# A layer with attention and experts: output products in float32, context and rows loaded ahead, 32 attention units written out

## What was changed

The output products are made once, in float32, with neither context nor `W_out` split. The context tiles of the first batch are loaded in units 19 to 26, each tile into a place of its own, those of the second batch after the loop, as the places of `probs` come free. Rows of `x` and of the base are four deep; the sums of tiles 0 and 1 are made in unit 30. The gathered expert rows go straight to their place. The 32 units are written out, without the loop, without stand-in units before and after, and without the zeros stored for these. The last denominator is taken after tile 1 instead of tile 3.

```diff
-LATE = 4
+LATE = 2
...
 # SyncE
-            with sp.Fori(0, UNITS // UN) as it:
-                for lu in range(UN):
...
+            for lu in range(UNITS):
...
+                if lu == UNITS // 2 + 2:
+                    for t in range(4):
+                        load_rows(t)
+                if UNITS // 2 + 3 <= lu < UNITS // 2 + 3 + TB:
+                    load_ctx(lu - UNITS // 2 - 3)
+                if lu + 2 < UNITS:
+                    store_max(lu + 2)
+                if lu:
+                    store_ctx(lu - 1)
+            for t in range(TB, TB + QT):
+                load_ctx(t)
+            for t in range(4, 4 + QT):
+                load_rows(t)
+            store_ctx(UNITS - 1)
+            for t in range(TB + QT, NT):
+                load_ctx(t)
+                load_rows(t - QT)
+            for t in range(NT - QT, NT):
+                load_rows(t)
...
 # GpSimd
-            pool.wait_ge(f_y, NF - 2)
-            nc.gpsimd.memset(probs[:, 6:8, :, :], 1.0).then_inc(t_set, 1)
-            nc.gpsimd.memset(acc[:, 1, :, :, :], 1.0).then_inc(t_set, 1)
...
+                            pool.indirect_dma_start(y_pick[:, t, pick, :], None, yd,
+                                                    bass.IndirectOffsetOnAxis(ap=pos[:, pick, t:t + 1], axis=0)).then_inc(o_y[t % 4], 16)
-            for t in range(NT):
-                pool.wait_ge(o_hi, t + 1)
-                nc.gpsimd.tensor_tensor(ct_lo[:, t % 4, :, :], ct[:, t % 4, :, :], ct_hi[:, t % 4, :, :].bitcast(F32),
-                                        ALU.subtract).then_inc(o_lo, 1)
...
 # ScalarE
-                nc.scalar.activation(ct_hi[:, t % 4, :, :], ct[:, t % 4, :, :], ACT.Copy).then_inc(o_hi, 1)
...
 # VectorE
+            for lu in range(UNITS):
+                for kt in range(8):
+                    if lu + 2 < UNITS:
+                        reduce(lu + 2, kt)
+                    if kt == 4 and lu:
+                        invert(lu - 1)
+                    if kt == 6 and lu:
+                        spread(lu - 1)
+                if lu + 2 < UNITS:
+                    negmax(lu + 2)
+                if lu:
+                    normalise(lu - 1)
+                if lu == UNITS - 2:
+                    route_weights()
+                    dve.wait_ge(s_bias, 16)
+                    rows_sum(0)
+                    rows_sum(1)
-            V.tensor_copy(wo_hi, wo).then_inc(o_whi, 1)
...
-            V.tensor_tensor(wo_lo, wo, wo_hi.bitcast(F32), ALU.subtract).then_inc(o_wlo, 1)
...
 # TensorE
-            weighted(None, -1, 7, True, False)
-            with pe.Fori(0, UNITS // UN) as it:
-                for lu in range(UN):
...
+            for lu in range(UNITS):
+                for kt in range(8):
+                    scores(lu, kt)
+                    if lu + 2 < UNITS:
+                        fill_pair(lu + 2, kt)
+                    if kt:
+                        weighted(lu, kt - 1)
+                    elif lu:
+                        weighted(lu - 1, 7)
+                    for name in misc_of(lu, kt):
+                        misc(lu, name)
+            weighted(UNITS - 1, 7)
...
-                    for j, (a, b) in enumerate([(ct_hi, wo_hi), (ct_hi, wo_lo), (ct_lo, wo_hi)]):
-                        last = mm(bank[h][:, 0:D], a[:, t % 4, c, :], b[:, c, :],
-                                  start=c == 0 and j == 0, stop=c == PAIRS - 1 and j == 2)
+                    last = mm(bank[h][:, 0:D], ct[t][:, c, :], wo[:, c, :], start=c == 0, stop=c == PAIRS - 1)
```

More of the change, by code:

```diff
@@ L39 @@
 UNITS = GROUPS * 2 * (L // QH)
-UN = 16
 EPS = 1e-5
@@ L116, in build @@
         KT = KT4[:, 0, :, :]
-        y_stage.append(KT_raw[:, 1, :, :].rearrange("p a b -> p (a b)"))
+        ct_at = [big[:, o:o + 8 * P] for o in (23552, 24576, 25600, 26624, 13312, 14336)]
+        ct_at += [KT_raw[:, 1, g, :] for g in range(2)] + [big[:, kt * 8 * P:(kt + 1) * 8 * P] for kt in range(8)]
+        ct = [a.rearrange("p (c q) -> p c q", c=8) for a in ct_at]
         QT_raw, QTs = sb_both("QT", [P, 4, QH])
@@ L224, in build @@
         t_cst = [sem(f"t_ctx_stored{i}") for i in range(2)]
[L225 to L228, removed]
         o_w = sem("o_w_in")
-        o_in = [sem(f"o_tile_in{i}") for i in range(2)]
-        o_ct = [sem(f"o_ctx_in{i}") for i in range(4)]
+        o_in = [sem(f"o_tile_in{i}") for i in range(4)]
+        o_ct = [sem(f"o_ctx_in{i}") for i in range(NT)]
         o_y = [sem(f"o_rows_picked{i}") for i in range(4)]
@@ L241, in build, with misc_index, q_ready @@
         BODY = []
-        for lu in range(UN):
[L243 to L258, removed]
+        for lu in range(UNITS):
+            names = {0: ["K0"], 1: ["K1"]}.get(lu % 4, []) if lu // 4 + 1 < GROUPS else []
+            names += ["T1"] * (lu + 3 < UNITS) + ["DEN"] * (lu > 0)
+            BODY += [(lu, n) for n in sorted(names, key=lambda n: SLOT[n])]
+        MISC = PRO + BODY + [(UNITS, "DEN")]
+        def misc_index(lu, name):
+            return MISC.index((lu, name))
         def misc_of(lu, slot):
             return [n for l, n in BODY if l == lu and SLOT[n] == slot]
-        def at(it, lu, per, plus=0):
-            return per * lu + plus if it is None else it * (UN * per) + (per * lu + plus)
+        def q_ready(v):
+            return {0: 4, 1: 5}[v] if v < 2 else misc_index(v - 3, "T1") + 1
+        ADDS = [1, 1, 2, 2, 3, 4, 5, 6]
         YS_ALL = [16 + 16 * ((NF + 1 - h) // 2) for h in range(2)]
@@ L274, in base_part @@
             return raw[:, low], w[:, third], w[:, low]
-        fills = [[(lu, j) for j in range(16)] for lu in (-2, -1)]
+        fills = [[(v, j) for j in range(16)] for v in range(2)]
         items = PRO[:4] + fills[0] + PRO[4:] + fills[1]
@@ L402, in load_max, with store_ctx, load_ctx, load_rows @@
                                  md[v % 2, e * QT:(e + 1) * QT, :].rearrange("(o t) p -> o (t p)", o=1)).then_inc(t_mx[v % 2], 16)
-            store_max(None, -2)
+            def store_ctx(u):
+                sp.wait_ge(t_nrm, u + 1)
+                sp.dma_start(cd[u * P:(u + 1) * P, :], ctx_nrm[:, u % 2, :]).then_inc(t_cst[u % 2], 16)
+            xo = x.rearrange("b (t p) d -> (b t) p d", p=P)
+            def load_ctx(t):
+                b, tb = divmod(t, TB)
+                half, q0 = divmod(tb, QT)
+                units = (b + 1) * UNITS // 2 - 1 + half
+                sp.wait_ge(t_cst[0], 16 + 16 * ((units + 1) // 2))
+                sp.wait_ge(t_cst[1], 16 + 16 * (units // 2))
+                if b:
+                    sp.wait_ge(t_pv, 8 * (UNITS - 1) + tb + 1)
+                    sp.wait_ge(t_add, 6 * (UNITS - 1) + ADDS[tb])
+                src = cd[P * b * 16:P * (b + 1) * 16, :].rearrange("(c s p) q -> s p c q", s=2, p=P)
+                sp.dma_start(ct[t], src[half, :, :, q0 * P:(q0 + 1) * P]).then_inc(o_ct[t], 16)
+            def load_rows(t):
+                if t >= 4:
+                    sp.wait_ge(o_done, t - 3)
+                sp.dma_start(fx[:, t % 4, :], xo[t]).then_inc(o_in[t % 4], 16)
+                sp.dma_start(fy[:, t % 4, :], yd[t * P:(t + 1) * P, :]).then_inc(o_in[t % 4], 16)
+            store_max(0)
             for n in (NF - 4, NF - 3, NF - 2, NF - 1):
@@ L408, in _ @@
                 sp.wait_ge(f_ys[h], YS_ALL[h])
-            load_max(None, -2)
-            store_max(None, -1)
+            load_max(0)
+            store_max(1)
             sp.dma_start(wo, w_out.rearrange("(c p) d -> p c d", p=P)).then_inc(o_w, 16)
-            with sp.Fori(0, UNITS // UN) as it:
-                for lu in range(UN):
[L415 to L451, removed]
@@ L453, in load_rows @@
-            def load_rows(t):
-                if t >= 2:
-                    sp.wait_ge(o_done, t - 1)
-                sp.dma_start(fx[:, t % 2, :], xo[t]).then_inc(o_in[t % 2], 16)
-                sp.dma_start(fy[:, t % 2, :], yd[t * P:(t + 1) * P, :]).then_inc(o_in[t % 2], 16)
-            for t in range(NT + 2):
-                if t < NT:
-                    load_ctx(t)
-                if t >= 2:
-                    load_rows(t - 2)
+            for lu in range(UNITS):
+                if lu + 4 < UNITS:
+                    sp.wait_ge(t_misc, misc_index(lu - 3, "T1") + 1)
+                    load_q(lu + 4)
+                if lu + 1 < UNITS:
+                    load_max(lu + 1)
+                g = lu // 4 + 1
+                if lu % 4 == 0 and g < GROUPS:
+                    if lu:
+                        sp.wait_ge(t_pv, 8 * lu)
+                    load_v(g)
+                if lu % 4 == 2 and g + 1 < GROUPS:
+                    sp.wait_ge(t_misc, misc_index(lu - 1, "K1") + 1)
+                    load_k(g + 1)
+                if lu == UNITS // 2 + 2:
[7 more added lines that the diff above has]
+                    store_ctx(lu - 1)
@@ L580, in _ @@
-            for t in range(NT):
-                pool.wait_ge(o_hi, t + 1)
```

(124 more changed lines are left out.)

242 lines of the change are left out of this document (75 added, 167 removed).

## What the kernel has to compute

```python
xn = layernorm(x)                                     # x: 2 x 1024 x 256, float32
qkv = xn @ W_attn                                     # 16 query heads of 16, 4 key heads, 4 value heads of 64
q, k = rope(q), rope(k)
probs = softmax(einsum("bkgqd,bkld->bkgql", q, k) / 4)   # 1024 x 1024 for each of 2 x 16 heads
ctx = einsum("bkgql,bkle->bkgqe", probs, v)           # 16 heads of 64: 1024 wide
attn = ctx @ W_out + b_out                            # W_out: 1024 x 256
ffn = silu_mul(xn @ base_gate_up) @ base_down + (two of eight experts, by weight)
out = x + attn + ffn
```

## The kernel as it stood

| | before |
|---|---|
| time, median of 3 | 1032.27 us |
| the three times | 1032.32, 1032.27, 1029.63 us |
| the profiled execution's own time | 1029.38 us |
| its span | 1027.4 us |
| PE busy (matmul) | 912.4 us, 89% |
| PE weight loads busy | 497.8 us, 48% |
| VectorE busy | 696.0 us, 68% |
| ScalarE busy | 460.9 us, 45% |
| GpSimd busy | 670.8 us, 65% |
| mean granted TensorE clock | 0.962 |

### Its profile

One profiled execution on the slowest core, in us unless ns is written; L12 is line 12 of the kernel. 1 busy time (PEld: TensorE's weight loads), 2 busy tenths in 40 slices (PEclk: granted clock), 3 DMA queues, 4 the chain that ended last, 5 costly groups with the idle time before them and its releaser, 6 DMA issues.

```text
span 1027.4 us, 17993 instructions
## 1 busy us (share of the span) xinstructions
PE 912.4 (89%) x5026; PEld 497.8 (48%) x5027; DVE 696.0 (68%) x1020; ACT 460.9 (45%) x749; POOL 670.8 (65%) x373
## 2 busy tenths in 40 slices
PE   4866599699989999799999999989999999993776
PEld 2545488588778777433333333323333333331776
DVE  5848765344545666477777777858778778775867
ACT  2541122122223222366666666656666666663221
POOL 2548347304533000299999999979999999996533
PEclk9898799899999999999999999999999999997988
DMA  6798445233361112212223122221222321225464
GB/s 214 220 260 295 127 163 181 90 112 105 110 174 52 42 41 58 78 32 73 59 52 101 53 52 57 73 80 48 56 59 64 92 68 32 62 68 158 146 205 133
DMA packets 143252, 106.50 MB, mean 104 GB/s; under 512 B 38916, under 2 KB 133124, under 8 KB 142664
## 3 DMA queue, kind: packets, MB, share of 16 engines
q1 hardware_dynamic: 127080, 75.80, 25.5%
q0 software_dynamic: 4736, 14.68, 4.3%
q10 hardware_dynamic: 11360, 15.08, 4.3%
HBM read 57.42 MB, written 42.08 MB: 97 GB/s over the span
## 4 chain that ended last, share of the span: by engine, by line
PE 67%; DVE 9%; DMA 8%; issue 6%; POOL 4%; ACT 3%; SPq 2%; ACTq 0%; POOLq 0%; DVEq 0%
PE ps L1311 25%; PE ps_s L1303 10%; PE ps L1191 7%; PE ps_f L1170 7%; PE ps_f L1294 5%; PE ps L1268 3%; POOL xd L520 3%; PE ps_s L1170 3%; DMA wrk<-yd 2%; PE ps L1261 2%; ACT r_eq L751 2%; DMA xt_in<-xd 2%; DVE wrk L1095 2%; PE ps_f L1177 2%; DMA kd<-wrk 2%
## 5 line engine op out<-in xcount | busy, mean ns | idle before, releaser
L995 DVE TENSOR_REDUCE mpart<-ps_f 128x2 f32<-128x1024 f32 x256 | 309.2, 1218 | 126.3 <-PE ps_f L1294 113.0
L746 ACT ACTIVATE big<-ps_s 128x1024 f32<-128x1024 f32 x256 | 261.7, 1022 | 133.1 <-PE ps_s L1303 132.4
L564 POOL TENSOR_TENSOR big<-big 128x1024 f32<-128x1024 f32 x128 | 298.8, 2375 | 0.5
L1311 PE MATMUL ps<-big,mid 128*64 128x512 f32 x1032 | 280.3, 619 | 5.4 <-ACT r_eq L751 1.4
L574 POOL TENSOR_TENSOR big<-big 128x1024 f32<-128x1024 f32 x64 | 151.4, 2366 | 25.7 <-ACT big L746 24.9
L1303 PE MATMUL ps_s<-QT_r,KT_r 64*128 64x512 f32 x512 | 128.1, 497 | 5.6 <-issue 2.4
L1303 PEld LDWEIGHTS ps_s<-QT_r,KT_r 64*128 64x128 f32 x512 | 47.9, 183 | 174.8 <-ACT big L746 132.0
L1294 PE MATMUL ps_f<-KT_r,QT_r 64*128 64x512 f32 x512 | 101.9, 394 | 0.0
L1311 PEld LDWEIGHTS ps<-big,mid 128*64 128x64 f32 x1032 | 51.4, 135 | 103.0 <-issue 86.1
L1370 PE MATMUL ps_s<-big_r 128*128 128x256 f32 x384 | 55.7, 312 | 33.5 <-DVE wrk L1100 18.0
L1170 PE MATMUL ps_f<-big_r,xT_hi 128*128 x232 | 76.9, 412 | 0.0
(11 more groups left out here) (163 smaller groups left out, 1450.4 us busy)
## 6 DMA issues: line engine op xcount, KB each, us to landing
mid<-qd SPq DMA_DIRECT2D x36, 256.0 KB, 2.9
cd<-big SPq DMA_DIRECT2D x33, 256.0 KB, 2.1
qd<-wrk SPq DMA_DIRECT2D x16, 512.0 KB, 3.3
big<-cd SPq DMA_DIRECT2D x16, 512.0 KB, 5.7
yd<-wrk SPq DMA_DIRECT2D x55, 128.0 KB, 1.7
mid<-kd SPq DMA_DIRECT2D x20, 256.0 KB, 3.7
xt_in<-xd SPq DMA_DIRECT2D x39, 128.0 KB, 2.1
big<-L_ffn_expert_gate_up ACTq DMA_DIRECT2D x4, 1024.0 KB, 8.9
```

Of the source, the lines that this page charges most:

```text
L564: nc.gpsimd.tensor_tensor(o, o, probs[:, kt, :, :], ALU.add).then_inc(t_add, 1)
L746: nc.scalar.activation(probs[:, kt, :, :], ps_s[:, :].rearrange("p (h q) -> p h q", h=2), ACT.Exp, scale=SCALE).then_inc(t_e, 1)
L995: V.tensor_reduce(mpart[:, lu % 2, 4 * qt:4 * qt + 4].rearrange("p (e k) -> p e k", k=2)[:, :, kc], ps_f[kc][:, :].rearrange("p (e k) -> p ...
L1311: last = mm(ps_ctx[e * DV:(e + 1) * DV, :], v_nat[:, g2, kt, :], probs[:, kt, e, :], start=start, stop=stop)
```

## Timing with the edit

Faster: a run takes 4.1% less time than it did.

The changed kernel took 988.81 us (median of 4, 987.72 to 989.79), before 1031.43 us (median of 4): a ratio of 0.9589, 95% interval 0.957 to 0.9607, 42.6 us faster. The profiled execution took 988.92 us, with a span of 987.1 us, 40.3 us shorter than before. It had been forecast at 993 us, between 980 and 1008.

The account below looks back on a forecast made before the run. TensorE was to bind the output stage at 65.5 us. Attention's end, 933.0 - 3.5 - 5 - 2 + 3 = 925.5, gave a span of 991 and a time of 993 us, range 980 to 1008.

Parts of the forecast that it names:

- The output stage would be bound by TensorE, and take 65.5 us: Output stage after attention: TensorE binds it; 16 tiles 61 us, late denominator 1, last add and store 3.5; 65.5 instead of 94.
- a bound worked out from the value products: Output products: 1.03 us per full float32 product of 512 columns, so at most 4.1 us a tile; 3.8 likelier.
- GpSimd would slow VectorE in the output stage: Output stage before the change: VectorE is slowed, its bias add taking 1206 ns; the change takes GpSimd's work out.
- The row sums of two output tiles, made by VectorE in unit 30, would cost 3 us: Attention unit 30: row sums run against GpSimd and may hold up the next denominator; 3 us lost.
- The turn of the loop costs 3.5 us: Attention loop: its turn cost TensorE 2.45 + 1.05 us of issue, 3.5 us saved by writing the units out.
- Leaving out the stand-in first passes of the last two units gives 5 us: Last two attention units: 2 x 16 products left out, 6.4 us, counted as 5 because GpSimd needs six 2.4 us sums per unit.
- Leaving out the stand-ins ahead of unit 0 gives 2 us: Ahead of attention's first unit: dropping the stand-in work there gives 2 us.
- The way to slower, code fetched once instead of looped: Attention units written out: every second unit loses 3.5 us, 16 times, giving 1049 us; chance of slower 0.03.

## Looking back

### Why the prediction was right, and where it missed

The kernel became 42.6 us faster because its output stage shrank from 94.4 to 59.6 us of the profiled span. That is the main cause, 34.8 of 40.3 us; 18.8 of these come with the split alone taken out, as TensorE's idle time before its output products falls from 33.5 to 13.0 us. The direction, the main cause and the range were right; of the terms around it several were wrong, and they partly cancelled. Differences from the changed kernel's 988.81 us below are between two series, good to some 3 us.

**The output stage would be bound by TensorE, and take 65.5 us.** Right in mechanism: TensorE is never idle before an output product after the change, and was for 33.5 us before. A tile was put at 3.8 us, under a bound worked out from the value products, and takes 3.45; with the end, 59.6 us. (Eight value records in 2.11 us give 1.06 us a step and a bound of 4.2 us; the forecast wrote 1.03 and 4.1, which changes nothing.) Float32 products are no gain to TensorE by themselves: 48 split products, two tiles, run in 5.99 us where nothing holds them up, 3.0 us a tile, the eight in float32 in 3.45, both at a granted clock of 1.00, and its busy time in the stage stayed at 56 us (55.7 before). What went is the waiting. With the split alone taken out of the kernel before, the stage fell by 18.8 us and the time by 17.7. The other 16.0 us came with the rest of the change, the loads ahead and the end of the stand-in unit above all; 11.6 of them are TensorE's one wait for the first context. How these 16 divide between the first tile's load, the rows four deep and the tail is read from traces and was not isolated: loading the first batch's context late in the changed kernel cost 4.3 us, and issuing it 4.5 us sooner in the kernel before without the split bought 1.4 us of the wait and no gain that is clear of the noise.

**GpSimd would slow VectorE in the output stage.** Right: 1206 ns for a bias add before, 425 ns with the split gone, 1219 ns with one GpSimd subtraction a tile, whose result nobody reads, put into the changed kernel, which cost 6.2 us. The slowed additions of the kernel before last up to 2.5 us, beside subtractions of 2.47 us. The Trainium skill, in "SBUF — State Buffer", section "SBUF: two separate sides", says that GpSimd and a VectorE instruction with two inputs in SBUF or in a two-port mode take a shared pair of ports as an exclusive lock for the whole instruction. The 2.5 us beside 2.47 us agree with it.

**The row sums of two output tiles, made by VectorE in unit 30, would cost 3 us.** This is the step that failed. The path was named rightly (a late denominator), the size was not: 10.7 us. The 3 us stood without a working; they are little more than one GpSimd sum of 2.4 us. In the attention units GpSimd makes its sums in rows of up to six without a pause, and one small operation on 128 x 16 values lasted 11.25 us, to the end of such a row, and the first row sum 5.50 us. With the sums made behind the last unit, attention ended 10.9 us sooner and the kernel took 978.75 us, 10.1 less. The lock for the whole instruction, of which the Trainium skill's section "SBUF: two separate sides" speaks, would let VectorE in at the end of one sum; here it was kept out over several, and the measurement decides.

The trace before had one operation of this kind, right behind its last unit. VectorE's copy of `W_out` for the split ran 4.20 us, to 938.09, while GpSimd's last two sums ended at 934.7 and 937.0. VectorE's subtraction of the same size took 2.29 us, so by an estimate from that row the copy was kept out past the end of the first sum. Its additions in the output stage, with 2.5 us at most, did not show this.

```profile
932.36 4.64 POOL L564 TENSOR_TENSOR big<-big 128x1024 f32<-128x1024 f32 x2
...
933.89 4.20 DVE L1079 CAST big_r<-wrk 128x2048 fp32r<-128x2048 f32 x1 [0.32 <-DVE big L1032]
```

**The turn of the loop costs 3.5 us.** Right in kind, a third too small: between the context copies of units 15 and 16 stand 19.87 us before and 15.17 us after, so 4.7 us. The Trainium skill, in "Runtime: NRT & Kernel Launch", section "Instruction fetch mechanics", says that a taken branch whose target is outside of the current window forces a fetch before execution goes on. TensorE's gaps of 2.45 and 1.05 us at the turn, labelled issue, agree with that, and no run here shows the fetch itself.

```profile
664.22 0.60 ACT L751 ACTIVATE r_eq<-ps 128x512 f32<-128x512 f32 x1 [0.50 <-PE ps L1311]
684.09 0.60 ACT L751 ACTIVATE r_eq<-ps 128x512 f32<-128x512 f32 x1 [2.37 <-PE ps L1311]
```

```profile
657.25 0.60 ACT L681 ACTIVATE r_eq<-ps 128x512 f32<-128x512 f32 x1 [0.22 <-PE ps L1257]
672.42 0.60 ACT L681 ACTIVATE r_eq<-ps 128x512 f32<-128x512 f32 x1 [0.22 <-PE ps L1257]
```

(The first fence is the timeline of the kernel before at the loop's turn, the second that of the kernel after at the same units.)

**Leaving out the stand-in first passes of the last two units gives 5 us.** Units 29 and 30 took 28.16 us after and 31.40 before, 3.2 us less; with unit 31, which took 14.1 us against 14.4 where the row sums stood behind it, it is 3.6. The forecast capped the gain by GpSimd's six sums, but in unit 29 and most of unit 30 TensorE never waits for GpSimd. By the trace the chain of scores and exponentials caps it: a step without a first pass takes 1.61 or 1.62 us against 1.67 with one, and its scores start 0.05 us after the exponential before them has ended.

```profile
896.99 1.02 ACT L706 ACTIVATE big<-ps_s 128x1024 f32<-128x1024 f32 x1
...
898.06 0.50 PE L1245 MATMUL ps_s<-QT_r,KT_r 64*128 64x512 f32 x2
...
898.60 1.02 ACT L706 ACTIVATE big<-ps_s 128x1024 f32<-128x1024 f32 x1
...
899.68 0.49 PE L1245 MATMUL ps_s<-QT_r,KT_r 64*128 64x512 f32 x2
```

Some 1.8 of the 3.2 us came from something else that went with the stand-in units, the small products that prepared their queries and keys: three steps with such a product took 2.42, 2.25 and 2.26 us before, and without it 1.87, 1.67 and 1.62 after.

**Leaving out the stand-ins ahead of unit 0 gives 2 us.** Attention began 4.5 us sooner, and for another reason: 3.7 us were gained at 177 us, at the first expert tile, which had waited for a scatter that ran beside the storing of 2 MB of zeros. With these zeros put back into the changed kernel it took 993.19 us, 4.4 more. The forecast gave these stores no price. The other 0.8 us were not traced.

**Not forecast: the ordinary units became shorter.** Of the 12.6 us between units 1 and 31, 4.7 are the loop's turn and 3.2 units 29 and 30; some 4.7 us remain for 27 ordinary units, 0.17 us each. Steps of the same form stand 1.69 us apart before and 1.67 after. The units before wait against values worked out from the loop's counter, those after against constants; that this is the cause was not tried.

**The way to slower, code fetched once instead of looped.** The forecast gave it 1049 us. It did not happen: TensorE has no gap of this kind in the units written out.

Put together: the forecast had attention end at 925.5 and the span at 991, measured were 927.5 and 987.1. At the end of attention the errors nearly cancel. The row sums cost 7.7 us more than forecast, the first passes gave 1.8 less, and the lower clock behind the hole left the last unit 1.2 longer. Against this stand 2.7 us more at the start, 1.2 at the loop's turn and 4.7 in the ordinary units. That leaves attention 2 us late. The output stage, 5.9 us shorter than forecast, turns this into a span 3.9 us shorter. That the time came within 5 us of the forecast is in part luck.

### What to carry to other kernels

Before replacing three rounded products by one exact one, or the reverse, count what the split asks of the other engines: here TensorE's work was the same 56 us either way, and 18.8 us hung on splits that ScalarE and GpSimd made, one of which made a VectorE addition nearly three times as long (1206 against 425 ns). Work moved into the shadow of another stage must be priced against what the other engine does there: some 4 us of sums, beside GpSimd's row, became a hole of 10.7 us, because something urgent stood behind them in the queue of their engine. And stores that only feed stand-in data are not free when a load elsewhere waits for a scatter that runs beside them.

### What the runs showed of the hardware

- A VectorE operation on tiles in SBUF waited out a row of GpSimd sums standing back to back, not one: 11.25 us for 128 x 16 values, ending at GpSimd's pause, and 7.07 us with the same operation behind the last unit. Beside the same row, at 898.50 and 899.26 us, two VectorE operations with an operand in PSUM took 0.73 and 0.69 us, as long as where GpSimd is idle. In the output stage before, with GpSimd's subtractions also in a row of four (9.76 us), VectorE got in between them, 2.50 and 2.51 us for an operation. What tells the two apart stays open.
- Eight float32 products of 128 x 128 by 256 columns take 3.45 us a tile at a granted clock of 1.00; of the rounded type 48 took 5.99 us at the same clock, so 24 take 3.0 us.
- TensorE's granted clock was 0.67 over 15 us in which it stood still and 0.89 in the 17 us behind; after the change it was 0.97 and 1.00. After the hole in unit 30, from 912 to 923 us, it was 0.50 up to 927.6 us, 0.92 from 927 to 932 and 1.00 from 932 to 940.
